# A decoder on eight cores: bias loads later in the queue, VectorE alone for the second layer's low halves, another order at two layers' first steps

## The chip, the cores and the metric

The kernel runs on the 8 NeuronCores of one Trainium2 chip. Each core computes one of the 8 batch elements (128 tokens of width 512) with the same program and reads all weights for itself, 90 MB per core; the cores exchange nothing. The metric is the device time in microseconds of the slowest core. The engines are TensorE (PE, with its weight loads PEld), VectorE (DVE), ScalarE (ACT), GpSimd (POOL) and SyncE (SP), which here issues the DMAs.

## The reference

A decoder of two layer groups, all in float32; every sublayer normalises x, computes and adds to x:

```python
x = x + L0_attn(layernorm(x))             # 32 heads of 128, 8 kv heads, int4 codes times scales, rope, causal
x = x + L0_xattn(layernorm(x), ctx, mask) # rmsnorm, then q, k, v with 32 heads of 128, position bias, mask
x = x + L0_ffn(layernorm(x))              # 8 experts of rank 64, the best 2
x = x + L1_attn(layernorm(x))             # 32 heads of 16, rope, causal
x = x + L1_xattn(layernorm(x), ctx)       # 32 heads of 128, 8 kv heads, biases
x = x + L1_ffn(layernorm(x))              # 512x512 and adapters of rank 16
```

The second sublayer, which the change is mostly about:

```python
score = einsum('bqhd,bkhd->bhqk', h_q, h_k) + position_bias[None]
score = softmax(where(m, score, -inf)); score = where(m, score, 0.0)
out = hidden + einsum('bhqk,bkhd->bqhd', score, h_v).reshape(b, lq, H * DH) @ w_out.T
```

## The kernel before, in words

The program calls the wide sublayers SELFATT (0), CROSS0 (1) and CROSS1 (3), the narrow one NARROW (2). "Second layer" is CROSS0, "last layer" CROSS1. A wide one runs in 8 steps of 4 heads each.

The weights are cut into 77 blocks of 128 x 2048 floats (1 MB), named by layer, kind and number, as (CROSS0, "v", 1); here v1 for short. `step_blocks` lists what a step s uses: in CROSS0 q of s, k of s+1, o of s-2 and v of s+1, in this order. `block_order` strings these lists into one order that all engines follow. A block passes four stations:

1. SyncE loads it in two halves into one of 5 raw buffers (`WeightStream.load`), after waiting (lines 234 to 239) until the block that lay there five blocks earlier has been read by all who had to.
2. ScalarE copies each half into the type float32r, the high part (`high`, L256).
3. VectorE (`low_vector`, L278) and GpSimd (`low_gpsimd`, L270) subtract the high part from the raw one: the low part. `pool_tiles` says how many of the four 128x512 tiles of a block GpSimd takes; VectorE does the rest in up to two instructions, one per half (a half of which GpSimd takes one tile is a 128x512 instruction for VectorE, a whole half is 128x1024). `pool_window` makes GpSimd wait, for v and o blocks of CROSS0, until the scores of a certain step are biased.
4. TensorE multiplies (`product`, L157 and L162): high by high and low, then low by high, 12 matmuls of 512 columns.

In CROSS0 a step does more: TensorE turns (transposes) keys, queries and probabilities through PSUM (L631), scores (L773), probabilities by values (L787). VectorE copies keys (`keys_of_step`, L1340) and values (`values_of_step`, L1388), adds the position bias to the scores (L1294), takes the row maximum (L1297), normalises the probabilities (L1302 to L1313), and computes the low part of the output (L1278). ScalarE reads projections (q_tok L972, k_tok L974), copies turned probabilities (L979) and queries (L1015), computes exponentials (L988) and the high part of the output (L997). Ahead of CROSS0's first query block stands a normalisation, whose transposes ScalarE copies into xT (L958). GpSimd computes the reciprocal root (L1556, L1557).

Nothing schedules this at run time: each engine's program is written out in the order of its calls (`attention` for TensorE and for ScalarE, `cross_attention_step` for VectorE, the loops of `low` for GpSimd, one list for SyncE), and semaphores connect them. Calls such as `high(task, hold)` or `low(task)` mean: all high (or low) parts up to some five blocks ahead of this task, less `hold` halves. SyncE's queue also holds the position bias of each step (256 KB, into one of three `head_mask` slots), and the rows bias_o, bias_ffn (256 KB each as spread over partitions) and bias_v (512 KB) of the last layer.

## Time and profile before

| what | value |
|---|---|
| runs | 414.94, 410.61, 413.93 us; median 413.93 |
| profiled execution | 411.67 us, span of its slowest core (4) 410.1 us |
| spans of cores 0 to 7 | 400.5, 409.6, 399.2, 409.3, 410.1, 401.9, 407.9, 400.8 us |
| PE, DVE, ACT, POOL busy | 91%, 71%, 59%, 29% of the span |
| chain that ended last | PE 73%, DVE 9%, DMA 8%, issue 6%, ACT 3% |
| DMA | 90.49 MB, mean 221 GB/s |
| second layer on core 4 | from about 133 to 262 us |
| last layer on core 4 | from about 324 to 400 us |

The profile is of one execution, so sums are made against its 411.67 us. Busy shares are means over stages with different limits. For an order change the timeline of each engine is of more use: a row shows the start, the duration, the operation and, in brackets, how long the engine was idle before it and what it was released by. The clock that is named is the granted one of TensorE (1.00 is 2.4 GHz, the lower level 0.50 is 1.2 GHz), as a mean over a stretch.

### The profile page before, as it was taken

The numbers are of one execution on the slowest core, as the hardware profiler recorded it, in microseconds if no ns is written. First come the engines' busy times: TensorE is split into PE (matmuls) and PEld (weight loads), VectorE is DVE, ScalarE is ACT, GpSimd is POOL, SyncE is SP. The second block draws the span as 40 slices with busy tenths as digits, with TensorE's granted clock in tenths as the row PEclk, the third lists the DMA queues.
The fourth block names the chain that finished last, engine by engine and source line by source line (L and its number), as shares of the span: only waits on it lengthen the run. The fifth ranks groups of instructions, "written<-read, shape, count | busy, mean of one in ns | idle before, by whom it ended". The sixth has DMA issues, their size and how long they took to land.

```text
span 410.1 us, 6369 instructions; the slowest of 8 cores (399.2 to 410.1 us)
## 1 busy us (share of the span) xinstructions
PE 372.3 (91%) x1681; PEld 267.3 (65%) x1681; DVE 290.8 (71%) x441; ACT 240.1 (59%) x541; POOL 117.5 (29%) x94
## 2 busy tenths in 40 slices
PE   1899999999999687899999989897989989999996
PEld 1455555555566466688788878675568667787764
DVE  0678666787466788989878878655794468887743
ACT  4012434434764678887887978563653367888630
POOL 0012111111311111121022042654860186665401
PEclk9899999999999899999999999998997999999999
DMA  7999899999986999999999968518293056971000
GB/s 141 340 281 320 195 245 259 297 208 276 245 260 138 294 305 316 315 336 291 313 306 323 324 194 317 185 28 301 56 342 116 2 152 207 282 236 48 0 2 26
DMA packets 28754, 90.49 MB, mean 221 GB/s; under 512 B 4352, under 2 KB 5120, under 8 KB 28720
## 3 DMA queue, kind: packets, MB, share of 16 engines
q1 hardware_dynamic: 28720, 90.09, 73.5%
q8 instruction: 15, 0.25, 0.3%
q14 instruction: 19, 0.16, 0.1%
HBM read 89.81 MB, written 0.26 MB: 220 GB/s over the span
## 4 chain that ended last, share of the span: by engine, by line
PE 73%; DVE 9%; DMA 8%; issue 6%; ACT 3%; SPq 1%; DVEq 0%; POOL 0%; ACTq 0%; POOLq 0%
PE proj_bank L157 13%; PE y_bank L173 10%; PE y_bank L157 7%; PE proj_bank L173 7%; DMA weights_raw<-weights_v 6%; PE proj_bank L162 6%; PE score_bank L773 5%; PE y_bank L162 4%; PE outT_bank L795 3%; PE turn_bank L631 3%; PE probsT_bank L631 3%; DVE weights_split L278 3%; DMA weights_raw<-weights_q 2%; PE outT_bank L787 2%; PE proj_bank L626 2%
## 5 line engine op out<-in xcount | busy, mean ns | idle before, releaser
L256 ACT ACTIVATE weights_split<-weights_raw 128x1024 fp32r<-128x1024 f32 x114 | 117.0, 1054 | 38.4 <-DMA weights_raw<-weights_v 13.7
L270 POOL TENSOR_TENSOR weights_split<-weights_raw,weights_split 128x512 fp32r<-128x512 f32 x65 | 94.3, 1477 | 138.3 <-ACT weights_split L256 63.8
L278 DVE TENSOR_TENSOR weights_split<-weights_raw,weights_split 128x1024 fp32r<-128x1024 f32 (+1 forms) x89 | 116.9, 1350 | 8.7 <-ACT weights_split L256 7.8
L157 PE MATMUL proj_bank<-weights_split,xT 128*128 128x512 f32 x144 | 41.3, 433 | 6.2 <-ACT xT L958 3.8
L173 PE MATMUL y_bank<-weights_raw,v_step 128*128 128x512 f32 x88 | 45.8, 608 | 0.0
L157 PE MATMUL proj_bank<-weights_split,contextT 128*128 128x512 f32 x160 | 42.0, 404 | 1.6 <-DVE v_step L1388 1.6
L157 PE MATMUL y_bank<-weights_split,outT 128*128 128x512 f32 x144 | 37.1, 399 | 0.4 <-ACT outT L997 0.4
L157 PEld LDWEIGHTS proj_bank<-weights_split,xT 128*128 128x128 f32 x144 | 28.0, 205 | 12.5 <-issue 7.1
L157 PEld LDWEIGHTS proj_bank<-weights_split,contextT 128*128 128x128 f32 x160 | 29.6, 190 | 9.6 <-issue 3.3
L988 ACT ACTIVATE probs<-score_bank,neg_max 128x128 f32<-128x128 f32 x74 | 26.2, 368 | 15.1 <-DVE neg_max L1297 15.0
L157 PEld LDWEIGHTS y_bank<-weights_split,outT 128*128 128x128 f32 x144 | 27.1, 190 | 7.5 <-issue 1.1
L1546 POOL TENSOR_TENSOR q_tok<-direct,crossed 128x512 f32<-128x512 f32 x9 | 11.5, 1281 | 70.0 <-DVE crossed L1255 66.3
L173 PE MATMUL proj_bank<-weights_raw,v_step 128*128 128x512 f32 x64 | 31.2, 592 | 0.0
L1297 DVE TENSOR_REDUCE neg_max<-score_bank 128x4 f32<-128x512 f32 (+1 forms) x19 | 12.8, 675 | 21.0 <-PE score_bank L773 19.5
L626 PE MATMUL proj_bank<-scales,row_choice 128*128 128x512 f32 x27 | 18.5, 686 | 9.9 <-DVE scales L1413 8.6
L979 ACT ACTIVATE probsT<-probsT_bank 128x512 f32<-128x512 f32 (+1 forms) x24 | 13.8, 575 | 22.1 <-PE probsT_bank L631 22.1
L173 PEld LDWEIGHTS y_bank<-weights_raw,v_step 128*128 128x128 f32 x88 | 16.4, 195 | 10.5 <-issue 8.9
L1175 DVE SCALAR_TENSOR_TENSOR weights_raw<-weights_raw,proj_bank 128x512 f32<-128x512 int32 x27 | 18.4, 682 | 6.0 <-DMA weights_raw<-weights_k 2.2
L162 PE MATMUL proj_bank<-weights_split,contextT 128*128 128x512 f32 x80 | 22.2, 399 | 0.0
L1015 ACT ACTIVATE qT<-turn_bank 128x512 f32<-128x512 f32 x17 | 10.1, 595 | 20.5 <-PE turn_bank L631 20.5
L631 PEld LDWEIGHTS probsT_bank<-ident,probs 128*128 128x128 f32 x104 | 12.2, 142 | 14.1 <-issue 13.1
L626 PE MATMUL turn_bank<-scales,row_choice 128*128 128x512 f32 x27 | 21.0, 778 | 0.0
(222 smaller groups left out, 647.0 us busy)
## 6 DMA issues: line engine op xcount, KB each, us to landing
weights_raw<-weights_q SPq DMA_DIRECT2D x50, 512.0 KB, 9.5
weights_raw<-weights_o SPq DMA_DIRECT2D x50, 512.0 KB, 7.7
weights_raw<-weights_k SPq DMA_DIRECT2D x24, 512.0 KB, 12.0
weights_raw<-weights_v SPq DMA_DIRECT2D x24, 512.0 KB, 10.5
head_mask<-in_position_bias SPq DMA_DIRECT2D x8, 256.0 KB, 10.2
head_mask<-in_scales SPq DMA_DIRECT2D x6, 256.0 KB, 9.0
kT_step<-in_scales SPq DMA_DIRECT2D x4, 256.0 KB, 8.7
weights_raw<-weights_moe_a SPq DMA_DIRECT2D x2, 512.0 KB, 8.7
```

The lines of the kernel that those rows point to most:

```text
L157: pe.matmul(out, stationary(HI, kt), moving(part, kt), start=first and kt == 0 and part == HI, stop=False, skip_group_check=True)
L162: done = pe.matmul(out, stationary(LO, kt), moving(HI, kt), start=False, stop=last and kt == KT - 1, skip_group_check=True)
L173: done = pe.matmul(out, stationary(kt), moving(kt), start=first and kt == 0, stop=last and kt == KT - 1, skip_group_check=True)
L256: act.activation(self.split_tiles(n, HI, half * h, half * (h + 1)), self.raw_tiles(n, half * h, half * (h + 1)), ACT.Copy).then_inc(self.h ...
L270: pool.tensor_tensor(self.split_tiles(n, LO, t, t + 1), self.raw_tiles(n, t, t + 1), as_f32(self.split_tiles(n, HI, t, t + 1)), ALU.subtra ...
L278: dve.tensor_tensor(self.split_tiles(n, LO, a, z), self.raw_tiles(n, a, z), as_f32(self.split_tiles(n, HI, a, z)), ALU.subtract).then_inc( ...
L626: pe.matmul(bcast_bank(r), row_choice[:, row:row + 1].broadcast_to([128, 128]), scales[:, r // SCALE_ROWS, :], start=True, stop=True).then ...
L631: last = pe.transpose(bank[:, h * 128:(h + 1) * 128], tok[:, h * 128:(h + 1) * 128], ident[:])
L773: last = pe.matmul(bank[:, h * 128:(h + 1) * 128], qT[:, h, :], keys, start=not masks, stop=True, skip_group_check=True)
L979: act.activation(probsT[:, cols_of(heads)], turned_probs(layer, s, part)[0][:, cols_of(heads)], ACT.Copy)\
L988: last = act.activation(probs_slot(layer, s)[:, h * S:(h + 1) * S], src[:, h * S:(h + 1) * S], ACT.Exp, bias=neg_max[:, slot(layer, s), h: ...
L1175: dve.scalar_tensor_tensor(raw, raw.bitcast(I32), 8.0, row, ALU.subtract, ALU.mult)\
```

## The change

It has five edits.

- `pool_tiles`: in CROSS0 GpSimd keeps a tile of k0, k1 and v0 alone. For v2 to v7 and o0 to o5 VectorE makes all low parts.
- SyncE: the rows bias_o and bias_ffn and bias_v move from the second layer's steps 1 and 5 to behind the load of the last layer's q0; from step 2 on the position bias is issued three blocks later.
- ScalarE: the two high halves of v1 go behind the normalisation's copies into xT; those of v2, q2 and k3 go behind the exponentials of step 0, and those of v3 behind the exponentials of step 1.
- VectorE in CROSS0: after the maximum of step 0 come the key copy and the normalisation of step 0 at once, low parts later; k3 behind the maximum of step 1, o0 and v3 into step 2.
- VectorE in CROSS1: in steps 0 and 1 the maximum (and v_all) come ahead of the low part.

```diff
--- before.py
+++ after.py
@@ -112,7 +112,7 @@
     if n in CODE_NUMBER:
         return 0
     if layer == CROSS0:
-        return int((kind == "o" and i < STEPS - 2) or (kind == "v" and i != 1) or (kind, i) in (("k", 0), ("k", 1)))
+        return int((kind, i) in (("k", 0), ("k", 1), ("v", 0)))
     return 2
 
 
@@ -590,19 +590,17 @@
             load(3 * RAW_SLOTS - 1)
             sp.dma_start(small_raw[:], a["small"]).then_inc(small_loaded, 16)
             for s in range(STEPS):
-                load(NUMBER[CROSS0, "v", s])
-                if s == 1:
-                    sp.wait_ge(stream.dequantized, KT * len(CODE_NUMBER))
-                    for to, name in rows:
-                        sp.dma_start(to[:], a[name].partition_broadcast(128)).then_inc(rows_loaded, 16)
+                load(NUMBER[CROSS0, "v", s] + 3 * (s >= 2))
                 if s >= 3:
                     sp.wait_ge(biased, s - 3 + 1)
                 if s == 2:
                     sp.wait_ge(stream.dequantized, KT * len(CODE_NUMBER))
                 sp.dma_start(head_mask[:, s % 3], a["position_bias"][s]).then_inc(head_bias_loaded[s % 3], 16)
-                if s == 5:
-                    sp.wait_ge(small_ready, 1)
-                    sp.dma_start(bias_v, a["bias_v"].partition_broadcast(128)).then_inc(bias_v_loaded, 16)
+            load(NUMBER[CROSS1, "q", 0] + 1)
+            sp.wait_ge(small_ready, 1)
+            sp.dma_start(bias_v, a["bias_v"].partition_broadcast(128)).then_inc(bias_v_loaded, 16)
+            for to, name in rows:
+                sp.dma_start(to[:], a[name].partition_broadcast(128)).then_inc(rows_loaded, 16)
             load(BLOCKS)
             for half in range(2):
                 cols = slice(half * D // 2, (half + 1) * D // 2)
@@ -1046,13 +1044,13 @@
                                 probs_back(layer, 0)
                                 queries_back(layer, 1)
                             if task == (CROSS0, "q", 0):
-                                high((CROSS0, "k", 1), hold=1)
+                                high((CROSS0, "k", 1), hold=3)
                                 queries_back(layer, 0)
+                                high((CROSS0, "k", 1), hold=2)
+                                exps(layer, 0)
                                 high(task)
-                                high((CROSS0, "v", 1), hold=1)
-                                exps(layer, 0)
-                            if task != (CROSS0, "q", 1):
-                                high(task)
+                            if task not in ((CROSS0, "q", 0), (CROSS0, "q", 1)):
+                                high(task, hold=2 * (task in ((CROSS0, "v", 0), (CROSS0, "k", 2))))
                     early = layer == CROSS0 and s < 2
                     if 1 <= s <= STEPS and not early:
                         probs_back(layer, s - 1)
@@ -1071,7 +1069,7 @@
                         high(last)
                     if s < STEPS and (layer, s) != (CROSS0, 0):
                         exps(layer, s)
-                    if late and layer == CROSS0:
+                    if late and layer == CROSS0 and s > 0:
                         high(last)
                     if layer == SELFATT and s == 2:
                         scales_high_part(1)
@@ -1112,8 +1110,7 @@
             norm(NORM_OF[CROSS0])
             act.wait_ge(k_turned, K_TURNS[CROSS0, "k", 0])
             read_task((CROSS0, "k", 1))
-            high((SELFATT, "o", STEPS - 1))
-            high((CROSS0, "k", 1), hold=3)
+            high((SELFATT, "o", STEPS - 1), hold=2)
             attention(CROSS0)
 
 
@@ -1340,19 +1337,20 @@
                 dve.tensor_copy(kT_step[:].rearrange("p h k -> p (h k)"), turn1).then_inc(k_ready, 1)
 
             def cross_attention_step(layer, s):
-                if 0 < s < STEPS and layer == CROSS0:
+                if 1 < s < STEPS and layer == CROSS0:
                     keys_of_step(s)
                 if s >= 1:
                     normalize(layer, s - 1)
                 if (layer, s) == (CROSS0, 0):
                     values_of_step(1)
                     row_max(layer, s)
-                    low((CROSS0, "k", 1))
-                if layer == CROSS0:
-                    if s >= 1:
-                        low(step_blocks(layer, s - 1)[-1])
+                    keys_of_step(1)
+                if (layer, s) == (CROSS0, 1):
+                    low((CROSS0, "q", 0))
+                if layer == CROSS0 and s >= 2:
+                    low(step_blocks(layer, s - 1)[-1])
                     for task in step_blocks(layer, s):
-                        if task[1] in "qk" and task != (CROSS0, "k", 2):
+                        if task[1] in "qk":
                             low(task)
                 if s < STEPS and layer == CROSS1:
                     for part, heads in query_parts(layer, s):
@@ -1362,13 +1360,16 @@
                         dve.scalar_tensor_tensor(qT[:, some], heads4(query_bank(layer, s, part))[:, some], HD ** -0.5,
                                                  bias.unsqueeze(2).broadcast_to([128, len(heads), S]),
                                                  ALU.mult, ALU.add).then_inc(q_ready, 1)
-                    low((layer, "q", s))
+                    if s >= 2:
+                        low((layer, "q", s))
                 if (CROSS1, "v", 1) in step_blocks(layer, s):
                     values_back(1)
                 if s < STEPS and (layer, s) != (CROSS0, 0):
                     row_max(layer, s)
+                if layer == CROSS1 and s < 2:
+                    low((layer, "q", s))
                 if (layer, s) == (CROSS0, 1):
-                    low((CROSS0, "k", 2))
+                    low((CROSS0, "k", 2), hold=2)
                 if s >= 1:
                     out_low(layer, s - 1)
                 if s > 0 and (CROSS0, "v", s + 1) in step_blocks(layer, s):
```

ScalarE, from the last high parts ahead of the normalisation to the second query read, before:

```order
L256 ACTIVATE weights_split<-weights_raw 128x1024 x6
L958 ACTIVATE xT<-turn_bank,ln_weight 128x128 x2
L958 ACTIVATE xT<-score_bank,ln_weight 128x128 x2
L974 ACTIVATE k_tok<-proj_bank 128x512
L256 ACTIVATE weights_split<-weights_raw 128x1024 x4
L972 ACTIVATE q_tok<-proj_bank,factor 128x512
L256 ACTIVATE weights_split<-weights_raw 128x1024
L1015 ACTIVATE qT<-turn_bank 128x512
L256 ACTIVATE weights_split<-weights_raw 128x1024 x4
L988 ACTIVATE probs,exp_sum<-masked_scores,neg_max 128x128 x4
L256 ACTIVATE weights_split<-weights_raw 128x1024
L972 ACTIVATE q_tok<-proj_bank,factor 128x512
```

And changed:

```order
L256 ACTIVATE weights_split<-weights_raw 128x1024 x4
L956 ACTIVATE xT<-turn_bank,ln_weight 128x128 x2
L956 ACTIVATE xT<-score_bank,ln_weight 128x128 x2
L972 ACTIVATE k_tok<-proj_bank 128x512
L256 ACTIVATE weights_split<-weights_raw 128x1024 x4
L970 ACTIVATE q_tok<-proj_bank,factor 128x512
L256 ACTIVATE weights_split<-weights_raw 128x1024
L1013 ACTIVATE qT<-turn_bank 128x512
L256 ACTIVATE weights_split<-weights_raw 128x1024
L986 ACTIVATE probs,exp_sum<-masked_scores,neg_max 128x128 x4
L256 ACTIVATE weights_split<-weights_raw 128x1024 x4
```

Two high halves (of v1) have moved from ahead of the four xT copies to behind the k_tok read. The four exponentials of step 0 now follow the query copy by one high half; before there were four between. Four high halves instead of one now stand between these exponentials and the next q_tok.

VectorE, from the maximum of step 0 on, before:

```order
L1294 TENSOR_TENSOR masked_scores<-score_bank,head_mask 128x512
L1297 TENSOR_REDUCE neg_max<-masked_scores 128x4
L278 TENSOR_TENSOR weights_split<-weights_raw,weights_split 128x512
L278 TENSOR_TENSOR weights_split<-weights_raw,weights_split 128x1024 x3
L1340 COPY kT_step<-turn_bank 128x512
L1302 RECIPROCAL inv_sum<-exp_sum 128x4
L1305 TENSOR_SCALAR inv_sum<-inv_sum,row_any 128x4
L1313 TENSOR_TENSOR probs<-probs,inv_sum 128x512
L278 TENSOR_TENSOR weights_split<-weights_raw,weights_split 128x1024 x2
L278 TENSOR_TENSOR weights_split<-weights_raw,weights_split 128x512
L278 TENSOR_TENSOR weights_split<-weights_raw,weights_split 128x1024
L1294 TENSOR_TENSOR masked_scores<-score_bank,head_mask 128x512
```

And changed, from the same place:

```order
L1291 TENSOR_TENSOR masked_scores<-score_bank,head_mask 128x512
L1294 TENSOR_REDUCE neg_max<-masked_scores 128x4
L1337 COPY kT_step<-turn_bank 128x512
L1299 RECIPROCAL inv_sum<-exp_sum 128x4
L1302 TENSOR_SCALAR inv_sum<-inv_sum,row_any 128x4
L1310 TENSOR_TENSOR probs<-probs,inv_sum 128x512
L278 TENSOR_TENSOR weights_split<-weights_raw,weights_split 128x1024 x4
L1291 TENSOR_TENSOR masked_scores<-score_bank,head_mask 128x512
L1294 TENSOR_REDUCE neg_max<-masked_scores 128x4
```

The key copy and the normalisation of step 0 have moved ahead of all four low instructions; the instructions of size 128x512 are gone. It goes on, changed:

```order
L278 TENSOR_TENSOR weights_split<-weights_raw,weights_split 128x1024 x2
L1275 TENSOR_TENSOR outT<-outT_bank,outT 128x512
L1389 COPY v_step<-proj_bank 128x512
L1337 COPY kT_step<-turn_bank 128x512
L1299 RECIPROCAL inv_sum<-exp_sum 128x4
L1302 TENSOR_SCALAR inv_sum<-inv_sum,row_any 128x4
L1310 TENSOR_TENSOR probs<-probs,inv_sum 128x512
L278 TENSOR_TENSOR weights_split<-weights_raw,weights_split 128x1024 x10
L1291 TENSOR_TENSOR masked_scores<-score_bank,head_mask 128x512
```

Behind the normalisation of step 1 (its last row here is the one that writes probs) there are now ten low instructions in a row, where there were six.

SyncE's queue, from the row loads on, before:

```order
L243 DMA weights_raw<-weights_q 128x1024 x2
L597 DMA bias_o<-in_bias_o 128x512
L597 DMA bias_ffn<-in_bias_ffn 128x512
L602 DMA head_mask<-in_position_bias 128x512
L243 DMA weights_raw<-weights_v 128x1024 x2
L243 DMA weights_raw<-weights_q 128x1024 x2
L243 DMA weights_raw<-weights_k 128x1024 x2
L602 DMA head_mask<-in_position_bias 128x512
L243 DMA weights_raw<-weights_v 128x1024 x2
```

And changed, from the same place:

```order
L243 DMA weights_raw<-weights_q 128x1024 x2
L598 DMA head_mask<-in_position_bias 128x512
L243 DMA weights_raw<-weights_v 128x1024 x2
L243 DMA weights_raw<-weights_q 128x1024 x2
L243 DMA weights_raw<-weights_k 128x1024 x2
L243 DMA weights_raw<-weights_v 128x1024 x2
L243 DMA weights_raw<-weights_q 128x1024 x2
L243 DMA weights_raw<-weights_k 128x1024 x2
L598 DMA head_mask<-in_position_bias 128x512
```

The first position bias here (of step 1) is no longer behind the two rows and their wait; the next one (of step 2) has moved behind the v, q and k loads.

## Rows read from the trace of the kernel before

**Rows 1.** The cores: span from first to last instruction, mean granted clock.

```profile
core 0: 400.5 us, clock 0.991
...
core 4: 410.1 us, clock 0.973
```

**Rows 2.** Timeline of TensorE (PE), core 4: start, duration, line, operation, [idle before <-releaser].

```profile
137.53 2.75 PE L157 MATMUL proj_bank<-weights_split,xT 128*128 128x512 f32 x8 [3.83 <-ACT xT L958]
...
145.49 0.63 PE L631 MATMUL turn_bank<-ident,q_tok 128*128 128x128 f32 x4 [1.51 <-ACT q_tok L972]
...
157.06 0.63 PE L631 MATMUL probsT_bank<-ident,probs 128*128 128x128 f32 x4 [2.29 <-DVE probs L1313]
...
158.53 1.13 PE L787 MATMUL outT_bank<-probsT,v_step 128*128 128x128 f32 x8 [0.40 <-ACT probsT L979]
...
168.43 2.11 PE L157 MATMUL proj_bank<-weights_split,contextT 128*128 128x512 f32 x8 [1.65 <-DVE v_step L1388]
...
187.75 0.60 PE L631 MATMUL probsT_bank<-ident,probs 128*128 128x128 f32 x4
...
205.48 1.13 PE L787 MATMUL outT_bank<-probsT,v_step 128*128 128x128 f32 x8 [1.27 <-ACT probsT L979]
...
245.92 0.63 PE L631 MATMUL probsT_bank<-ident,probs 128*128 128x128 f32 x4 [1.07 <-DVE probs L1313]
```

**Rows 3.** Window: busy PE, PEld, DVE, ACT, POOL; clock, DMA share, GB/s.

```profile
137.00:145.00 8.00, 6.45 (x20) 4.81 (x20) 7.33 (x11) 5.75 (x10) 0.00 (x0) 0.79 0.96 264
```

**Rows 4.** Timeline of ScalarE (ACT), core 4, second layer.

```profile
134.25 1.06 ACT L256 ACTIVATE weights_split<-weights_raw 128x1024 fp32r<-128x1024 f32 x1 [6.20 <-DMA weights_raw<-weights_v]
...
136.78 0.61 ACT L958 ACTIVATE xT<-turn_bank,ln_weight 128x128 fp32r<-128x128 f32 x2
...
179.00 0.40 ACT L988 ACTIVATE probs<-masked_scores,neg_max 128x128 f32<-128x128 f32 x1 [0.38 <-DVE neg_max L1297]
...
180.55 1.99 ACT L256 ACTIVATE weights_split<-weights_raw 128x1024 fp32r<-128x1024 f32 x2
```

**Rows 5.** Timeline of SyncE's queue (SPq): the DMA issues of block v1.

```profile
125.01 1.93 SPq L243 DMA_DIRECT2D weights_raw<-weights_v  x2
```

**Rows 6.** Waits of SyncE, 100 to 262 us: total, times, longest.

```profile
SPq L237 <- POOL weights_split L270: 31.3, 10, 10.0
...
SPq L595 <- DVE weights_raw L1175: 7.6, 1, 7.6
```

**Rows 7.** Timeline of VectorE (DVE), core 4, second layer.

```profile
163.40 3.58 DVE L278 TENSOR_TENSOR weights_split<-weights_raw,weights_split 128x512 fp32r<-128x512 f32 x2
...
182.12 1.82 DVE L278 TENSOR_TENSOR weights_split<-weights_raw,weights_split 128x512 fp32r<-128x512 f32 x2
...
212.99 0.68 DVE L1340 COPY kT_step<-turn_bank 128x512 f32<-128x512 f32 x1
...
214.81 6.36 DVE L278 TENSOR_TENSOR weights_split<-weights_raw,weights_split 128x1024 fp32r<-128x1024 f32 x6
222.40 0.69 DVE L1294 TENSOR_TENSOR masked_scores<-score_bank,head_mask 128x512 f32<-128x512 f32 x1 [1.22 <-PE score_bank L773]
...
225.14 0.69 DVE L1388 COPY v_step<-proj_bank 128x512 f32<-128x512 f32 x1 [0.59 <-PE proj_bank L162]
...
227.48 0.68 DVE L1340 COPY kT_step<-turn_bank 128x512 f32<-128x512 f32 x1
```

**Rows 8.** Window after the second layer, columns as in rows 3.

```profile
266.00:275.00 9.00, 8.49 (x36) 6.63 (x35) 4.33 (x15) 5.42 (x13) 4.05 (x4) 0.87 0.13 54
```

**Rows 9.** Timeline of all engines, first steps of the last layer.

```profile
330.74 1.86 DVE L278 TENSOR_TENSOR weights_split<-weights_raw,weights_split 128x1024 fp32r<-128x1024 f32 x1 [0.91 <-ACT weights_split L256]
...
332.52 0.68 DVE L1297 TENSOR_REDUCE neg_max<-score_bank 128x4 f32<-128x512 f32 x1
...
336.02 0.63 PE L631 MATMUL probsT_bank<-ident,probs 128*128 128x128 f32 x4 [0.66 <-DVE probs L1313]
...
340.91 2.08 PE L157 MATMUL proj_bank<-weights_split,xT 128*128 128x512 f32 x8 [1.02 <-DVE v_all L1404]
```

## The prediction, made before the changed kernel had run

> **What bounds the kernel now.** The table of cores comes first: core 4 is the last, at 410.1 us, while core 0, with the same program, needs 400.5 [rows 1]. So it counts what core 4 loses that core 0 doesn't. TensorE's timeline, read for its bracketed waits, comes next: in the second layer (from 133 to 262 us) it waits 3.83 us for xT, 1.51 for q_tok, 2.29 for probs, 1.65 for v_step, and later 1.27 and 1.07 [rows 2]. Between these it runs back to back; its steps are 14.5 us apart where nothing waits. The window from 137 to 145 us shows a mean granted clock of 0.79: part of it ran at the lower level (1.2 GHz), after the 3.83 us idle [rows 3]. 8 us x 0.21 = 1.7 us lost. The stalls and this clock loss, 13.3 us, are what a reordering can win in this layer, and no more.
>
> ScalarE's timeline says why the first stall is there: before it turns xT, its program takes two high halves of block v1, whose DMA was issued at 125.01 and landed only at 134.25; xT starts at 136.78, though the transposes were done at 137.53 - 3.83 = 133.7 [rows 2, 4, 5]. SyncE's waits say why the DMA is late: it waited 7.6 us (L595) for the last dequantized tile, to be allowed to load two bias rows that nobody needs for 170 us, and 31.3 us in ten waits for GpSimd's tiles (L237) before it could refill raw buffers [rows 6].
>
> **Part 1: ScalarE's two halves behind xT, bias rows away.** With the halves of v1 moved, ScalarE is free at 133.7 and the first product of q0 can start at about 134.1 instead of 137.53: 3.4 us earlier. The idle shrinks to some 0.4 us, so I let the 1.7 us of clock come back too. v1's loads can't be issued before block o6 is used by TensorE, a little under 123 us as I estimate from the block order, so they gain only 2 us from the wait, and 0.75 MB less stand ahead of them. It doesn't matter much: with the reorder they are needed at about 135. Even with the 9.2 us from issue to landing that they take now (134.25 - 125.01), they are there at 132.
>
> **Part 2: row maximum, exponentials and probabilities of step 0 first.** VectorE has its normalisation behind it at about 137.1 (its x update needs GpSimd's rstd, which doesn't move). Then follow the low half of v1 (2.3), the copy of kT (0.6), q1 and k2 (4.6), v_step (0.6), the mask and the maximum (1.4): 146.6 us. Here a whole low instruction costs 1.14: six of them, one half-sized, take 6.36 and a pair with a half-sized one 1.82, so the whole one costs (6.36 - 1.82) / 4 = 1.14 and the half-sized one 0.68 [rows 7]. The exponentials take 1.55 (179.00 to 180.55) [rows 4]: 148.2. Normalising ends at 149.6, and TensorE turns probs there instead of at 157.06. But the gain of 7.4 doesn't hold: ScalarE now has four high halves (2.0 per pair [rows 4]) between the exponentials and q_tok, so q_tok comes at 152.8 and probsT at 153.9; the product with probsT starts at 154.0 instead of 158.53 [rows 2]. Gain: 4.5 us.
>
> **Part 3: VectorE makes all low halves.** Twelve GpSimd tiles go (v2 to v7, o0 to o5), and twelve half-sized instructions become whole: 12 x 0.46 = 5.5 us more on VectorE. In an undisturbed step (kT copy at 212.99 to kT copy at 227.48, 14.49 us) VectorE waits 1.22 + 0.59 [rows 7]. It is busy 12.7; with 2 x 0.46 more, 13.6, still under TensorE's 14.49. That is the cover, 0.9 us a step; if it goes, each step grows by what is missing. Against it, VectorE is no longer slowed: the same pair of low instructions takes 3.58 with a GpSimd tile beside it (163.40) and 1.82 without [rows 7], so 1.8 comes back there. On this the Trainium skill (SBUF — State Buffer, "Who interferes with whom") says that a VectorE instruction with two SBUF inputs and a GpSimd one that reads SBUF block each other for a whole instruction. By that rule all slow pairs under GpSimd's tiles vanish, and the trace agrees: without these 1.8 the entry gain below would be 2.9 and not 4.7.
>
> Where the low halves lie matters more than their number. In the changed order o0 and v3 go behind the normalisation of step 1, so ten whole ones stand in a row there: 10 x 1.14 = 11.4 us. I put that normalisation's end at 163.0 (the maximum of step 1 at 156.3 to 157.7, k3's halves 2.3, three copies 1.8, ScalarE's exponentials at 160.2, the rest 0.9 and gaps). Then the maximum of step 2 starts at 174.4; with it (1.4), outT and v_step (1.2), the small weights (1.4), v4 (2.3), kT and the next normalisation (1.8) VectorE is at 182.5, and TensorE, which has waited here and there for 6 us in all since 133.7, turns probs of step 2 at about 183.0 instead of 187.75 [rows 2]. So the entry is worth **4.7 us** on core 4, with 3.0 (VectorE's chain late by what one pair costs, 1.7) and 6.5 (no such wait) as ends.
>
> After that the 1.27 at 205.48 goes: it is ScalarE late behind a load that SyncE issued late, behind GpSimd's tile. The 1.07 at 245.92 is probs behind low halves slowed by GpSimd's tiles of the next layer's first block; these now run some 6 us earlier, when VectorE has slack. **2.3 us** together, ends 0 and 2.6.
>
> **Part 4: position biases.** Each goes three blocks later from step 2 on, behind loads that themselves wait for low halves made after the maximum that frees its buffer. So the wait on `biased` holds up nothing any more. It is needed two steps later, over 20 us, and costs nothing. bias_v and the two rows (1 MB) now go behind the load of the last layer's q0, about 262 us, in a stretch where 54 GB/s are moved [rows 8]; first needed about 30 us later. Nothing.
>
> **Part 5: last layer, steps 0 and 1.** The maximum at 332.52 waited without an idle gap behind a low half that has stood in the queue since 330.74; TensorE then waited 0.66 for probs and 1.02 for v_all [rows 9]. With maximum and v_all ahead of the low halves both go: **1.7 us**, ends 0.7 and 2.0. The low halves of q3 and o1, later by 1 to 2 us, are needed two products further on.
>
> **Sum.** 4.7 + 2.3 + 1.7 = 8.7 us off the profiled execution's 411.67 (span 410.1 and 1.6 around it): 403.0. The median of the runs, 413.93, is 2.3 above it; with the whole difference it would be 405.2. I take **404**. The ends of the terms alone give 3.7 to 11.1 us, 400.6 to 410.2.
>
> **Rivals.** A: *the slow cores become like the fast ones.* Core 0 loses less to late loads, and keeps perhaps 5 us of the gain (395.5); if all cores meet there, and core 4's entry wait was all late data, the time is 399 to 401. For it: the spread of 9.6 us between cores [rows 1] arises where data is late. Against: part of it comes after this layer.
> B: *the loads stay late.* Eight cores read at once, and faster ones ask for more in the same time. If from issue to landing it stays above 12 us in every step, the 1.27 recurs in some steps and the entry gives only part 1: 3.4 + 1.7 + 1 = 6, less 2 to 3 for the waits that recur: 408 to 411, about the same as before.
> C, the slower side: *VectorE becomes the bound of the second layer.* Place: from the ten low halves of step 2 to the end of step 7. It decides if VectorE's 1.8 us of waiting per step can't be used, because it waits for scores and v that TensorE makes only after VectorE's own normalisation. Then each of 6 steps grows by 0.9, 5.5 us, and the late start of step 2 eats the entry's 4.7: 411.7 - 1.7 + 5.5 = 415.5 on the profiled base, 417.8 on the median's. For it: VectorE's 13.6 of 14.49. Against: in that step it waits 1.22 just before the maximum, which is the slack that the longer o half uses. The Trainium skill (Perfetto Trace Analysis, "Optimizing Scalar/DVE Operations") advises offloading from a saturated VectorE, even to GpSimd, and warns that the shared read port may undo it; this change does the reverse. By the first half of that rule C holds, by the warning the forecast. The row at 163.40 speaks for the warning.
> D: *half of it does nothing*, since another core with other losses becomes the last: 410 to 413.
>
> **Chances.** Forecast (401 to 408) 0.55; A 0.13; B 0.14; C 0.07; D 0.11. Under 1% can't be told from no change here (409.8 to 418). Faster by over 1%: 0.55 + 0.13 + most of B's half = 0.76; same: 0.18; slower: 0.06. The range of 8 in 10 takes in A's upper part and most of B: 399.5 to 411.5.
>
> **What would show it.** Right: TensorE's wait before its first product with xT under 1 us, granted clock 1.0 from 134 to 146; probs of step 0 turned near 150 and the first product with probsT near 154; probs of step 2 turned at 183; no wait over 0.5 us in steps 3 to 7; step period 14.5; no GpSimd tile between 136 and 231; last layer's two waits gone; cores closer together. Wrong: TensorE waiting for probs or v_step in steps 3 to 6 (C), ScalarE still waiting for DMAs there (B), or the gain of the entry lost at the ten low halves of step 2.

## The result, and the profile after it

The changed kernel takes 411.69 us (median of 20 runs), the kernel before 413.94: ratio **0.994 [0.992, 0.996]**. So the change is real, but only 2.3 us; forecast were 10 us (404.0), and the range ended at 411.5. Medians are over all executions; ratios leave out those in which the cores of one half of the chip (0 to 3 or 4 to 7) ran longer at a lower clock. The profiled execution took 410.85 us, with a span of 409.3. From the table of cores:

```profile
core 4: 402.1 us, clock 0.977
core 5: 409.3 us, clock 0.969
core 6: 405.6 us, clock 0.975
core 7: 400.1 us, clock 0.991
```

The cores are nearly as far apart as before [rows 1]. Another one is the last, but the mean over the eight hardly moved in the two profiled executions: 404.9 before, 404.7 after.

TensorE's timeline of core 5 tells more (start, duration, line, operation, [idle before <-releaser]). It can be laid straight on core 4 of before, since both begin the layer at the same time (132.6 and 132.7 us):

```profile
133.90 2.08 PE L157 MATMUL proj_bank<-weights_split,xT 128*128 128x512 f32 x8 [0.21 <-ACT xT L956]
...
150.20 0.63 PE L629 MATMUL probsT_bank<-ident,probs 128*128 128x128 f32 x4 [0.66 <-DVE probs L1310]
153.15 1.09 PE L629 MATMUL turn_bank<-ident,q_tok 128*128 128x128 f32 x4 [2.32 <-ACT q_tok L970]
...
184.78 0.63 PE L629 MATMUL probsT_bank<-ident,probs 128*128 128x128 f32 x4 [0.46 <-DVE probs L1310]
...
189.53 2.04 PE L785 MATMUL outT_bank<-probsT,v_step 128*128 128x128 f32 x8 [2.76 <-ACT probsT L977]
```

The entry did what was asked: the 3.83 us for xT are 0.21, and the first probabilities are turned at 150.20 instead of 157.06 [rows 2]. But two new stalls stand there, 2.32 us for q_tok and 2.76 us for probsT; both transposes and products behind them take about twice as long as elsewhere (1.09 against 0.63, 2.04 against 1.13). The windows confirm it (busy PE, PEld, DVE, ACT, POOL; clock, DMA share, GB/s):

```profile
150.00:160.00 10.00, 7.48 (x32) 6.64 (x33) 6.03 (x8) 8.84 (x12) 0.00 (x0) 0.66 1.01 304
156.00:180.00 24.00, 23.80 (x118) 19.64 (x118) 21.12 (x25) 18.95 (x36) 0.00 (x0) 0.94 0.96 260
186.00:194.00 8.00, 5.24 (x25) 4.56 (x24) 5.86 (x6) 4.52 (x6) 0.00 (x0) 0.79 0.97 313
```

Clock lost: 10 x 0.34 = 3.4 us at the first stall, 8 x 0.21 = 1.7 at the second. The turns of the keys mark the steps, and give the account of the layer:

| keys turned, us | step 0 | 1 | 2 | 3 | 4 | 5 | 6 | 7 |
|---|---|---|---|---|---|---|---|---|
| before, core 4 | 148.6 | 163.4 | 179.9 | 194.4 | 210.4 | 224.9 | 239.6 | 259.9 |
| after, core 5 | 143.4 | 161.2 | 175.9 | 196.1 | 210.5 | 225.6 | 240.1 | 259.3 |

5.2 us are won, 3 are lost to q_tok, some come back, and step 3 takes all of them. That isn't one bad core: the mean over the eight of step 1 (keys 0 to keys 1 in the table) rose from 16.1 to 17.2 us and that of step 3 (keys 2 to keys 3) from 14.5 to 18.8; steps 0 and 7 shrank from 13.7 to 10.5 and from 20.3 to 19.2. The wait for q_tok is 2.31 or 2.32 us on every core, the one for probsT 1.5 to 2.9.

The win at the entry is less general. Before, TensorE waited 3.3 to 3.8 us for xT on cores 1, 3, 4 and 6 alone, and 0.2 to 0.9 on the others. And seven of the eight cores, all but core 4, already had a stretch at the lower clock that began between 152 and 159 us, 1.7 us of loss each; laid on core 4, the one at 152 us in the changed kernel looks new, on the others it isn't.

ScalarE's timeline names both causes:

```profile
148.55 3.89 ACT L256 ACTIVATE weights_split<-weights_raw 128x1024 fp32r<-128x1024 f32 x4
152.34 0.66 ACT L970 ACTIVATE q_tok<-proj_bank,factor 128x512 f32<-128x512 f32 x1
...
184.69 1.06 ACT L256 ACTIVATE weights_split<-weights_raw 128x1024 fp32r<-128x1024 f32 x1
187.85 1.06 ACT L256 ACTIVATE weights_split<-weights_raw 128x1024 fp32r<-128x1024 f32 x1 [2.10 <-DMA weights_raw<-weights_o]
188.81 0.58 ACT L977 ACTIVATE probsT<-probsT_bank 128x512 f32<-128x512 f32 x1
```

First, four high halves between the exponentials and q_tok, which TensorE wants at 150.8. Second, the halves of block o2, for whose data ScalarE waits 2.10 us with probsT behind them in its queue. VectorE's and SyncE's timelines show what goes ahead of the late data (the 3.87 us in the first row are VectorE's wait for the scores of step 1, late with q_tok):

```profile
158.47 0.69 DVE L1291 TENSOR_TENSOR masked_scores<-score_bank,head_mask 128x512 f32<-128x512 f32 x1 [3.87 <-PE score_bank L771]
...
165.15 11.44 DVE L278 TENSOR_TENSOR weights_split<-weights_raw,weights_split 128x1024 fp32r<-128x1024 f32 x10
```
```profile
173.57 1.15 SPq L243 DMA_DIRECT2D weights_raw<-weights_o  x2
```

o2 goes into the buffer of k4, whose low halves are the seventh and eighth of the ten in a row. It is issued at 173.57, at the same time as in the kernel before (173.5), although the layer was 4 us ahead until then; its second half lands at 187.8. On the mean of the cores it is issued at 172.5 and lands at 186.2 us, before at 171.2 and 183.6: 1.3 us of the delay are the issue's, the rest comes after it. Between 155 and 180 us SyncE waits 15.8 us in both kernels; before 7.9 of them were for VectorE's low parts, 6.3 for a position bias to be used and 1.6 for GpSimd, now all are for VectorE's low parts. So the ten in a row took the place of the waits that the change removed. That their buffers are the cause is a reading of these rows: no run moves the low halves of k4.

The last layer's first steps, VectorE and TensorE of core 5:

```profile
333.49 1.52 DVE L1310 TENSOR_TENSOR probs<-probs,inv_sum 128x512 f32<-128x512 f32 x1
...
341.34 1.72 DVE L278 TENSOR_TENSOR weights_split<-weights_raw,weights_split 128x1024 fp32r<-128x1024 f32 x1
...
343.25 1.49 DVE L1310 TENSOR_TENSOR probs<-probs,inv_sum 128x512 f32<-128x512 f32 x1
```
```profile
344.89 0.63 PE L629 MATMUL probsT_bank<-ident,probs 128*128 128x128 f32 x4 [1.38 <-DVE probs L1310]
```

The two waits of [rows 9] are 0.29 and nothing, and a new one of 1.38 us stands one step later. From the last layer's normalisation to the end the cores take 86.1 us on the mean, 86.4 before.

### The profile page after: what moved, and what is told of

Read it like the earlier page. It is cut to its first block, busy times and chain, and to the rows that moved or that the text cites. A ratio compares the mean times of both kernels' runs of the same rounds, so it can differ in the third digit from the quotient of the medians.

```text
span 409.3 us, 6308 instructions; the slowest of 8 cores (400.1 to 409.3 us)
## 1 busy us (share of the span) xinstructions
PE 375.7 (92%) x1681; PEld 270.3 (66%) x1681; DVE 294.6 (72%) x441; ACT 239.3 (58%) x541; POOL 102.9 (25%) x82
## 4 chain that ended last, share of the span: by engine, by line
PE 72%; DVE 10%; DMA 6%; issue 6%; ACT 4%; POOL 1%; DVEq 0%; SPq 0%; ACTq 0%; POOLq 0%
PE proj_bank L157 12%; PE y_bank L173 10%; PE proj_bank L173 7%; PE y_bank L157 6%; PE proj_bank L162 6%; PE score_bank L771 5%; DVE weights_split L278 5%; PE turn_bank L629 4%; DMA weights_raw<-weights_o 3%; PE outT_bank L793 3%; PE y_bank L162 3%; PE probsT_bank L629 3%; PE outT_bank L785 2%; PE proj_bank L624 2%; ACT weights_split L256 2%
## 5 line engine op out<-in xcount | busy, mean ns | idle before, releaser
L256 ACT ACTIVATE weights_split<-weights_raw 128x1024 fp32r<-128x1024 f32 x114 | 115.5, 1054 | 24.7 <-PE y_bank L162 8.5
L278 DVE TENSOR_TENSOR weights_split<-weights_raw,weights_split 128x1024 fp32r<-128x1024 f32 (+1 forms) x89 | 120.3, 1395 | 5.2 <-ACT weights_split L256 4.1
L270 POOL TENSOR_TENSOR weights_split<-weights_raw,weights_split 128x512 fp32r<-128x512 f32 x53 | 79.8, 1532 | 151.8 <-ACT weights_split L256 135.7
L157 PE MATMUL proj_bank<-weights_split,xT 128*128 128x512 f32 x144 | 40.4, 426 | 1.6 <-ACT xT L961 1.3
L986 ACT ACTIVATE probs<-score_bank,neg_max 128x128 f32<-128x128 f32 x74 | 26.3, 369 | 13.4 <-DVE neg_max L1294 13.3
L173 PEld LDWEIGHTS y_bank<-weights_raw,v_step 128*128 128x128 f32 x88 | 16.6, 196 | 10.4 <-issue 8.8
L629 PEld LDWEIGHTS probsT_bank<-ident,probs 128*128 128x128 f32 x104 | 12.2, 142 | 13.1 <-issue 12.3
## 6 DMA issues: line engine op xcount, KB each, us to landing
head_mask<-in_position_bias SPq DMA_DIRECT2D x8, 256.0 KB, 10.6
```

What stands on the lines that cost most here:

```text
L157: pe.matmul(out, stationary(HI, kt), moving(part, kt), start=first and kt == 0 and part == HI, stop=False, skip_group_check=True)
L173: done = pe.matmul(out, stationary(kt), moving(kt), start=first and kt == 0, stop=last and kt == KT - 1, skip_group_check=True)
L256: act.activation(self.split_tiles(n, HI, half * h, half * (h + 1)), self.raw_tiles(n, half * h, half * (h + 1)), ACT.Copy).then_inc(self.h ...
L270: pool.tensor_tensor(self.split_tiles(n, LO, t, t + 1), self.raw_tiles(n, t, t + 1), as_f32(self.split_tiles(n, HI, t, t + 1)), ALU.subtra ...
L278: dve.tensor_tensor(self.split_tiles(n, LO, a, z), self.raw_tiles(n, a, z), as_f32(self.split_tiles(n, HI, a, z)), ALU.subtract).then_inc( ...
L629: last = pe.transpose(bank[:, h * 128:(h + 1) * 128], tok[:, h * 128:(h + 1) * 128], ident[:])
```

## The experiments

Each is a short diff from the kernel before (b_) or the changed one (a_). Stage times are means over the eight cores of the profiled run: "second layer" is from its normalisation's first transpose to the next layer's (before 128.0, after 127.3), "last stretch" from the last layer's to the end. The chips of the second and third group granted 0.81 of full speed for parts of the run, in the third group on every core, so runs there compare only with others of their group. In the second group no ratio could be formed; its total times (before: 417.29 us) are given and not compared, and its step times carry the argument. The fourth group ran on yet another chip.

### First group: SyncE's part, ScalarE's part, and the data taken away

b_sp: only SyncE's lines of the diff.

> The kernel before with SyncE's program of the change alone (bias rows and bias_v behind the load of the last layer's q0, position biases from step 2 on three blocks later). Theory LOADS (the loads of the second layer are near their bound, and what decides is when they are issued): v1 is issued about 2 us earlier (123 instead of 125.0), so the 3.8 us wait for xT on the late cores shrinks to under 2 us; 1 to 3 us faster than before, because the rows' 0.5 MB and 0.75 MB of biases also leave the stretch. Theory ORDER (only what stands ahead on ScalarE and VectorE decides): the wait for xT stays above 3 us on the late cores, time within 1 us of before.

409.57 us, ratio **0.990 [0.983, 0.996]**; second layer 125.9. This part alone, which the prediction costed at nothing, is at least as good as the whole change. Core 0, whose layer begins 3.0 us later than core 4's of before:

```profile
132.75 1.06 ACT L256 ACTIVATE weights_split<-weights_raw 128x1024 fp32r<-128x1024 f32 x1 [1.70 <-DMA weights_raw<-weights_v]
133.99 1.06 ACT L256 ACTIVATE weights_split<-weights_raw 128x1024 fp32r<-128x1024 f32 x1 [0.18 <-DMA weights_raw<-weights_v]
136.15 0.63 ACT L956 ACTIVATE xT<-turn_bank,ln_weight 128x128 fp32r<-128x128 f32 x2 [1.09 <-PE turn_bank L653]
```
```profile
136.92 2.08 PE L157 MATMUL proj_bank<-weights_split,xT 128*128 128x512 f32 x8 [0.21 <-ACT xT L956]
```

The halves of v1 still stand ahead of xT, but the data is there: issued 9.9 us before the layer begins instead of 7.7, and landed 7.0 us later instead of 9.2. ScalarE waits for TensorE, no longer the other way round, and TensorE's wait for xT is 0.21 or 0.22 us on all eight cores. Not all of it arrives: step 0 shrinks from 13.7 to 10.6 us, but step 1 grows from 16.1 to 17.7, as probs of step 0 are now waited for 2.6 to 4.0 us instead of 2.3. Which of the two moves, the rows' or the position biases', brings how much was not taken apart.

b_sp_entry: b_sp and ScalarE's first move.

```
- high(task)                         # v0, self-attention's last step
+ high(task, hold=2)
- high((SELFATT, "o", STEPS - 1)); high((CROSS0, "k", 1), hold=3)
+ high((SELFATT, "o", STEPS - 1), hold=2)
- high((CROSS0, "k", 1), hold=1)     # between q_tok and qT of step 0
+ high((CROSS0, "k", 1), hold=3)
```

> The run b_sp plus ScalarE's first move: the two high halves of v1 behind xT, and the halves between q_tok and qT of step 0 behind qT. The row maximum, the exponentials and the GpSimd tiles stay as before. First product with xT about 1 us after the keys are turned on all cores. My prediction gave this 3.4 us on the late cores. Theory LOADS: the late cores gain 3 us, the early ones nothing, and no stall for probsT appears in step 3, since o0 and v3 have their low halves early as before; 3 to 5 us faster than before. Theory ORDER: the gain is taken back by probs of step 0, one high half later than before, and the time is within 1.5 us of before.

409.06 us, 0.988 [0.984, 0.992]; second layer 126.5. No more than b_sp: my 3 to 5 us and the prediction's 3.4 were for a stall that SyncE's part had already removed.

b_lite and a_lite: only the first 256 columns of each half of the second layer's blocks k2 to o5 are loaded.

```
- sp.dma_start(to, dram[i, :, a * TILE:z * TILE])
+ sp.dma_start(to[:, 0:256], dram[i, :, a * TILE:a * TILE + 256])   # blocks k2 to o5
```

> The kernel before, but the blocks of the second layer from k2 to o5 load only a quarter of their bytes (the first 256 columns of each half; the rest of the buffer keeps an older block, and all instructions still run): the cost of late data in this layer taken away. The waits of the entry stay (v1 is loaded whole). Theory LOADS: every core becomes like the fastest core of before after the entry; 4 to 8 us faster. Theory ORDER: 0 to 3 us faster.

> The changed kernel with the same quarter loads. Theory LOADS (the ten low halves in a row release the buffers late, DMA moves 250 to 266 GB/s instead of 325 between 156 and 180 us, and block o2 comes too late): the 1.5 to 2.8 us wait for probsT in step 3 and the clock loss behind it vanish, DMA no longer matters, and this run is 5 to 8 us faster than the changed kernel and 3 to 6 us faster than b_lite, which still has the entry's stalls. Theory VECTOR (VectorE, not the data, is the bound of these steps): TensorE waits for probs or v_step instead, this run is within 2 us of b_lite and at most 3 us faster than the changed kernel. The 2.3 us wait for q_tok stays in both.

409.48 us, 0.987 [0.981, 0.993], second layer 125.9; and 410.72 us, 0.988 [0.980, 0.996], second layer **124.5**, on no core more than 124.9. The expected 3 to 6 us between them are 1.4 in the layer and nothing in the total. So late data costs the changed kernel 127.3 - 124.5 = 2.8 us in this layer and before 2.1, there mostly at the entry (step 0 falls from 13.7 to 11.6 us); and even with all data in time its order is worth only 1.4 us, since the stall for q_tok stays, and step 3 still takes 16.1 us on every core, against 14.5 in b_lite. It takes as long in a_steps2 below, where v_step (0.79 us) and probs (0.46) are waited for in it. So of the 4.3 us by which step 3 grew, 2.7 go with the late data and 1.6 stay without it; these are VectorE's, by the waits named.

### Second group: one repair each

a_probsT: in step 3 the halves of o2 behind probsT and qT.

```
- high(task, hold=2 * (task in ((CROSS0, "v", 0), (CROSS0, "k", 2))))
+ high(task, hold=2 * (task in ((CROSS0, "v", 0), (CROSS0, "k", 2), (CROSS0, "k", 4))))
```

> The changed kernel, but in step 3 of the second layer ScalarE copies probsT and qT first and takes the two high halves of block o2 behind them. Theory ORDER (the late data hurts only because probsT stands behind it): the 1.5 to 2.9 us wait for probsT goes on every core, and with it the clock loss at 188 us on the cores that have it; step 3 shrinks from a mean of 18.7 us to 15.5 to 16.5, and the time is 2 to 3 us under the changed kernel's 0.994 of before: ratio 0.987 to 0.990. Theory DATA (the stall moves to the next thing that needs late data): step 3 shrinks, but steps 4 and 5 grow by as much, or probs or v_step is waited for in the same step; ratio within 0.003 of the changed kernel's.

414.31 us. Step 3 takes 15.4 us, in its neighbours a_pool and a_last 17.3 and 16.6; step 4 takes 16.5 against their 15.4 and 15.2: on some cores the wait for probsT is now there, behind the halves of o3. Both theories held a part.

a_qtok_probsT: a_probsT, and `high(task)` of q0 behind the exponentials becomes `high(task, hold=2)`.

> a_probsT, and in step 1 ScalarE takes two high halves fewer ahead of q_tok; they come behind qT. q_tok is then ready about 151.1 instead of 153.0 us. The wait for it shrinks from 2.3 to about 0.4 us, step 1 from 17.2 to about 15, and VectorE's idle 3.9 us before the maximum of step 1 shrinks by 2, so the ten low halves and the loads behind them start 2 us earlier. If an idle of about 2 us is what brings the half clock at 152 us on every core, that drop goes too (another 1.7 us). Theory ORDER: second layer 123.5 us or less on the mean of the cores, ratio 0.980 to 0.985. Theory DATA: the halves of k3 and o0, 2 us later, make the low halves late, and the second layer stays above 125.5 us.

412.12 us. **Step 1 takes 13.7 us** on the mean instead of 17.2 (a_probsT: 16.9), and the stretch at the lower clock at 152 us, present on all eight cores of the changed kernel, is on none. Its second layer takes 125.1 us against 127.1. Of the 3.2 us won in step 1 against a_probsT, 1.7 are lost again at once: step 2 takes 17.4 us instead of 15.7, with a wait for probsT of 1.5 to 1.7 us on every core. In step 4 probsT is still waited for too (core 7: 4.07 us).

a_pool: the changed kernel with the old `pool_tiles`.

> The changed kernel with GpSimd's twelve tiles of the second layer back (v2 to v7, o0 to o5), the order of VectorE and ScalarE as changed. My prediction said that without the tiles VectorE is at its low halves 0.46 us longer for each but escapes slowed ones. If the ten whole low halves in a row are what delays the maximum of step 2 and the loads, this run has steps 1 to 3 shorter by up to 1 us and step 7 longer by 1.1 (the last step of the layer is 19.2 us without tiles, 20.3 with them): within 0.3% of the changed kernel. If slowed pairs weigh more, it is 2 to 4 us slower than the changed kernel.

416.97 us; second layer 128.9 us against 127.1 and 126.3 of its neighbours a_probsT and a_last, 0.6 and 1.6 of the differences being stretches at 0.81. The ten low halves in a row are faster with it (three of them are half-sized), and yet the layer isn't shorter:

```profile
158.71 3.01 DVE L278 TENSOR_TENSOR weights_split<-weights_raw,weights_split 128x1024 fp32r<-128x1024 f32 x2
...
164.65 9.84 DVE L278 TENSOR_TENSOR weights_split<-weights_raw,weights_split 128x512 fp32r<-128x512 f32 x10
...
176.99 2.17 DVE L1379 TENSOR_TENSOR small_w<-small_raw,small_w 128x1248 fp32r<-128x1248 f32 x1
```

A pair takes 3.01 beside a GpSimd tile (2.35 alone), the small weights 2.17 (1.45). What is clear of the clock is step 7: 20.4 us against 19.3 and 19.2, as before the change (20.3).

a_last: exponentials ahead of two high halves on ScalarE in the last layer's step 1, VectorE's low halves of its block v1 behind the next normalisation.

```
- if late and layer != CROSS0: high(last)      # ahead of exps
+ if late and layer == SELFATT: high(last)
- if late and layer == CROSS0 and s > 0:       # behind exps
+ if late and (layer == CROSS1 or layer == CROSS0 and s > 0):
- if (CROSS1, "v", 1) in step_blocks(layer, s): low((CROSS1, "v", 1))
```

> The changed kernel, but in step 1 of the last layer ScalarE runs the exponentials before its two high halves, and VectorE takes the low halves of the step behind the next normalisation (they then go with those of q2). In the changed kernel TensorE waits 1.38 us for probs of step 1 there, a wait that before did not exist, and the stretch from the last layer's norm to the end takes 86.1 us against 86.4. Theory: VectorE's queue, not TensorE, sets that step; the wait goes, and the stretch takes 84.8 to 85.2 us on every core. Rival: the slowed normalisation (1.5 us beside a GpSimd tile instead of 0.69) or the low halves that come later give it back: 85.8 or more.

412.62 us. A miss: on cores 4 to 7, whose records in this stretch are at full clock, it takes 86.6 us against 86.1. The 1.38 us went, 0.82 for probsT and 0.73 for the next probs came.

### Third group: the rest of the change, and two better candidates

> The changed kernel itself once more, beside the next three on one chip: 0.992 to 0.996 of before, the second layer 126.5 to 127.5 us on the mean of the cores, the wait for q_tok 2.3 us and a stretch at half clock at about 152 us on every core, a step 3 of 17 us or more on most.

> The changed kernel with SyncE's program of before: the bias rows after the loads of step 1, bias_v in step 5, the position biases three blocks earlier. All that the change does on ScalarE, VectorE and GpSimd stays. Theory QUEUE (the gain of the change is SyncE's alone, as b_sp with 0.990 on its own suggests, and the rest nets nothing or costs): 0.998 to 1.005 of before. Theory SUM (each part brings its share, as my prediction had it, with 4.5 us from the reordered entry): 0.988 to 0.994, since the reorder needs the loads of v1 only at 135 us.

after2: 414.61 us, 0.997 [0.992, 1.002]. a_nosp, with SyncE's program of before: 418.31 us, **1.003 [0.998, 1.008]**, second layer 130.7 against 128.7. With b_sp this closes the account: the gain is SyncE's. What the change does on ScalarE, VectorE and GpSimd nets nothing that can be told from noise, by the interval at most 0.2% faster or 0.8% slower.

a_steps: the moves of a_qtok_probsT, and in every step.

```
- high(task)                          # q0, behind the exponentials of step 0
+ high(task, hold=2)
- high(task, hold=2 * (task in ((CROSS0, "v", 0), (CROSS0, "k", 2))))
+ high(task, hold=2 * (task == (CROSS0, "v", 0) or task[:2] == (CROSS0, "k") and task[2] >= 2))
```

> The changed kernel with two moves on ScalarE: in step 1 only two high halves stand ahead of q_tok, and in every step from 1 on probsT and qT are taken ahead of the last two high halves, those of the o block, not in step 3 alone. Theory ORDER: what stalls TensorE in steps 2 to 6 is ScalarE waiting for a late load with probsT behind it; with all of them moved no wait for probsT over 0.5 us is left, step 1 takes 13.7 us, the others 14.5 to 15.5, the second layer 121 to 123.5 us, the ratio is 0.975 to 0.983. Theory DATA: the waits move to the exponentials or VectorE's low halves and the layer stays above 124 us, ratio 0.983 to 0.990.

410.60 us, 0.989 [0.978, 1.000]; second layer 124.6 against after2's 128.7, of which up to 3.0 us are stretches at 0.81 that after2 has more of. On chips without them the layer took 123.0 us (a_steps2) and 127.3 (the changed kernel).

a_best: a_steps, a_last, and in the last layer's step 2 the maximum ahead of the low halves (`low` from s >= 3 instead of 2) and two halves held behind probsT.

> a_steps, and in the last layer's steps 1 and 2 what a_last lacked: exponentials of step 1 ahead of the two high halves, VectorE's low halves of step 1 behind the next normalisation, in step 2 the maximum ahead of the low halves and probsT ahead of two high halves. a_last alone lengthened the stretch from the last norm to the end from 86.1 to 86.6 us, through a 0.8 us wait for probsT and a 0.7 us wait for probs of step 2. If these two were the whole price, the stretch is now 84.8 to 85.4 us and the run 1 us faster than a_steps; if the slowed low halves beside GpSimd's tiles only move their delay on, it is 86 or more.

415.37 us, 0.996 [0.991, 1.001]. A second miss: the last stretch takes 93.5 us against a_steps' 90.0 (86 at full clock), 2.5 of the difference at the lower level (0.50) that follows the new stall. VectorE's row shows the debt (core 1), one step later than before:

```profile
339.05 3.62 DVE L278 TENSOR_TENSOR weights_split<-weights_raw,weights_split 128x1024 fp32r<-128x1024 f32 x2
...
345.09 1.48 DVE L1310 TENSOR_TENSOR probs<-probs,inv_sum 128x512 f32<-128x512 f32 x1
```
```profile
346.71 0.70 PE L629 MATMUL probsT_bank<-ident,probs 128*128 128x128 f32 x4 [3.35 <-DVE probs L1310]
```

### Fourth group: what was still open

> a_steps once more, to narrow its interval. If ScalarE's order is the cause of the stalls that the change brought, the ratio is again 0.980 to 0.990, below the changed kernel's 0.992 to 0.996, and the interval excludes 1. If the first result was luck of the half-clock stretches, it is 0.990 to 0.996.

The same kernel as a_steps. **404.19 us, ratio 0.980 [0.975, 0.985]**: it beats the kernel before, by about what the prediction wanted from the change. The changed kernel was beside it on one chip only, in the third group, with 0.997 to its 0.989. Second layer 123.0 us, the mean of the cores 397.5. The two places, on its slowest core (3):

```profile
146.68 1.99 ACT L256 ACTIVATE weights_split<-weights_raw 128x1024 fp32r<-128x1024 f32 x2
148.58 0.67 ACT L970 ACTIVATE q_tok<-proj_bank,factor 128x512 f32<-128x512 f32 x1
```
```profile
149.39 0.63 PE L629 MATMUL turn_bank<-ident,q_tok 128*128 128x128 f32 x4 [0.43 <-ACT q_tok L970]
...
180.34 0.63 PE L629 MATMUL probsT_bank<-ident,probs 128*128 128x128 f32 x4 [0.46 <-DVE probs L1310]
```
```profile
146.00:156.00 10.00, 8.61 (x51) 6.87 (x50) 7.51 (x10) 10.00 (x16) 0.00 (x0) 1.00 0.99 321
156.00:180.00 24.00, 22.48 (x109) 17.47 (x107) 23.47 (x29) 21.00 (x39) 0.00 (x0) 1.00 0.96 280
180.00:194.00 14.00, 13.66 (x74) 11.64 (x75) 13.68 (x18) 11.03 (x21) 0.00 (x0) 1.00 1.02 335
```

Clock 1.00 in all three. The data comes hardly sooner after its issue (o2: 169.1 to 182.2 us, 13.1; in the changed kernel 14.2); ScalarE still waits for some of it, but nothing that TensorE needs stands behind. Not all is well: step 7 takes 20.7 us on the mean instead of 19.2, with waits for probs of 1.5 to 2.1 us on three cores, for a reason that wasn't looked for.

a_o0: a_steps with `low((CROSS0, "k", 2), hold=1)` instead of hold=2, o0's low halves ahead of the normalisation of step 1.

> a_steps, with o0's two low halves ahead of the normalisation of step 1 instead of behind it (eight in a row instead of ten). Theory ROW (their place delays the loads): v4's load, which waits for o0's low halves, is issued 3 to 4 us earlier, block o2 lands 2 us earlier or more, and since normalisation of step 1 comes 2.3 us later TensorE waits for probs 1 to 2 us longer in step 2; what step 2 loses, step 3 gains back in part; time within 0.3% of a_steps. Theory RATE (DMA, not the issue, sets the landing): v4 is issued earlier but o2 lands within 1 us of where it does in a_steps.

405.77 us, 0.980 [0.969, 0.992]; second layer 123.2. Core 3, which begins the layer 0.5 us later than in a_steps2: v4 issued at 159.5 instead of 162.0, landed at 170.4 instead of 171.0; o2 issued at 169.6 and 169.1, landed at 182.3 and 182.2. So the place of low halves sets the issue, but 2.5 us of earlier issue gave 0.6 of earlier landing, and o2's own issue hangs on k4, whose place this run leaves. Step 2 paid for it: 18.9 us instead of 15.6, through v_step (the row is core 5's; the wait is 2.89 or 2.90 us on every core),

```profile
163.93 3.75 PE L157 MATMUL proj_bank<-weights_split,contextT 128*128 128x512 f32 x8 [2.89 <-DVE v_step L1389]
```

and step 3 gave 1.6 of it back: it takes 14.5 us on every core, so with eight low halves in the row nothing holds it up any more. The time is the same within its wide interval.

a_vlast: a_steps, and `pool_tiles` returns 0 for the last layer's q and o blocks.

> a_steps, with the GpSimd tiles of the last layer's q and o blocks (q0 to o7) made by VectorE, as the change did in the second layer. Theory SLOWED (VectorE is late in the last layer because GpSimd's tiles slow its instructions: normalising takes 1.5 instead of 0.7 us, a half-block low up to 2.35): each block costs VectorE 2.4 us undisturbed against 1.2 to 2.35 now, a step 4.9 + 0.7 + 0.7 + 0.7 + 0.7 = 7.7 us of 9.8, the 1.39 us wait for probs of step 1 shrinks below 0.5, and the stretch from the last norm to the end is 84.7 to 85.5 us. Theory AMOUNT (VectorE simply has too much work there in the first steps): the wait grows, and the stretch is 86.5 us or longer, by about 1.2 us for each block more that VectorE can't hide.

413.10 us, 0.999 [0.993, 1.005]; last stretch **90.8 us** against a_steps2's 86.1, 1.9 of the difference at the lower clock level behind the longer wait. Here VectorE's instructions are undisturbed, and it is late all the same:

```profile
336.30 2.35 DVE L280 TENSOR_TENSOR weights_split<-weights_raw,weights_split 128x1024 fp32r<-128x1024 f32 x2
...
339.16 2.35 DVE L280 TENSOR_TENSOR weights_split<-weights_raw,weights_split 128x1024 fp32r<-128x1024 f32 x2
341.43 0.17 DVE L1301 RECIPROCAL inv_sum<-exp_sum 128x4 f32<-128x4 f32 x1
341.71 0.69 DVE L1312 TENSOR_TENSOR probs<-probs,inv_sum 128x512 f32<-128x512 f32 x1
```
```profile
342.55 1.09 PE L631 MATMUL probsT_bank<-ident,probs 128*128 128x128 f32 x4 [2.36 <-DVE probs L1312]
```

In the last layer's first steps the amount of work on VectorE decides, more than its slowing.

## Why the prediction was wrong, by its own steps

The time, 411.69, lies where rival D put it (410 to 413). Another core is the last, as D has it, but that isn't why so little came: the mean of the cores fell by 0.2 us only. Here is what became of each term.

**Part 1, right in its marks, wrong in its cause.** xT's wait is 0.21 us and the product starts at 133.90 (forecast 134.1). But b_sp does the same without ScalarE's move. The prediction wrote of v1's loads that they "gain only 2 us"; the issue did gain 2.2, and from issue to landing another 2.2 (7.0 instead of 9.2 us), with less in the queue ahead. "I let the 1.7 us of clock come back" failed: on core 5, laid on core 4 of before, the loss moved to the next stall and grew to 3.4. And the whole term was there to win on four cores of eight only.

**Part 2, the first failed step: its times right, the clock behind its stall left out.** Probs were turned at 150.20 (forecast 149.6), q_tok was ready at 153.0 (152.8) and the product with probsT began at 154.11 (154.0). The four halves and the late q_tok stand in the text, as a reason why the gain is 4.5 and not 7.4. TensorE's idle of 2.32 us is thus in the forecast; the 3.4 us of lower clock behind it are in no term, and of 5.2 us won at keys 0 only 2.2 are left at keys 1. a_qtok_probsT put a number on the whole stall: two halves moved, step 1 from 17.2 to 13.7 us.

**Part 3, the second failed step.** VectorE's side was close: ten lows in 11.44 us (11.4), probs of step 2 turned at 184.78 (183.0; the normalisation before the ten ended 2.1 us late), no wait for probs or v_step over 0.7 us, step period 14.5 to 15.0 in steps 4 to 6. The term of 4.7 us at that turn measured 3.0 (184.78 against 187.75). It was the lower end that the prediction gave, though that end took 1.7 us for a pair which the same part prices at 2.3. The failure is that the ten were costed for the maximum behind them only, and the probsT copy behind o2's halves on ScalarE not at all: "no wait over 0.5 us in steps 3 to 7" broke at 189.53 with 2.76 us and 1.7 of clock, and step 3 took 18.8 us on the mean instead of 14.5. Late data is 2.7 of that (a_lite); that the buffers held by the ten make it late is likely and not shown. Rival B said "the loads stay late", for the right stations but with the 1.27 us stall of before coming back, not a larger one elsewhere. Rival C's mechanism, VectorE as the bound, is there in step 3 alone, with 1.6 us.

The Trainium skill (SBUF — State Buffer, "Who interferes with whom") has a VectorE instruction with two SBUF inputs contend with a GpSimd one that reads SBUF. The rows agree: without a tile beside it the pair at 159.87 us took 2.35 us for two whole halves, where the smaller pair of before took 3.58 [rows 7]; a_pool took 3.01. How much is lost differs: 0.66 us beside a tile of 1.30 us (a_pool), 1.76 beside two tiles of 3.00 together (before).

The other rule weighed, again from the Trainium skill (Perfetto Trace Analysis, "Optimizing Scalar/DVE Operations"), is that offloading a saturated VectorE may make sense. It doesn't pay in the second layer (a_pool, step 7 1.1 us longer with GpSimd's tiles) and does in the last (a_vlast, 4.7 us longer without them).

**Later stalls, right.** The waits at 205.48 and 245.92 are gone, and on the mean steps 4 and 7 are 0.8 and 1.1 us shorter: of 2.3 us about 2. For step 7 the cause is shown too, as a_pool has the 1.1 us back.

**Part 4, put at nothing, with half of its effect left out.** It was looked at only for what the moved loads might delay; what their absence speeds up stands in part 1 and was set aside there ("It doesn't matter much"). It is worth 1.0% (b_sp), at least as much as the whole change.

**Part 5, third failed step.** The waits went, 0.3 of 1.7 us came. VectorE got to the same normalisation at 343.25 and before at 343.36, although the layer began 0.5 us earlier; the low halves put off were still to be made before it. The term was a wait taken for a cost.

**The last core.** The longest second layer of the eight shrank by 2.7 us (132.7 to 130.0), which did not all arrive either: the stretch from there to the last layer takes 57 to 61 us from core to core in both kernels, with stretches at the lower clock in changing places, and the last of the eight is one that loses there. What sets it wasn't tried.

## What to carry to other kernels

Look at what stands in an engine's queue between the moment an input is ready and the copy that TensorE waits for: moving work that needs late data behind those copies (a_steps, two lines) brought 0.8% more on the chip where both ran (0.989 beside 0.997), and 1.4% from chip to chip (0.980 beside 0.994), where the larger reordering brought nothing. Whether it needs that reordering is open: the two lines on top of b_sp were not tried, and b_sp (0.990) and a_steps never ran on one chip. When work is gathered in a row, count the buffers that it holds as well as the engine's time, and follow the load that the last of them releases. When a stall is priced, ask first whether another part of the same change removes it already, and what the consumer will wait for next.
